# Second layer's experts on ranked tiles of 128 chosen rows, gathered by GpSimd beside the attention

### What is the reference?

```python
def _L1_ffn_ref(x, W_qkv, b_qkv, W_gate, b_gate, W_experts, b_experts):
    ...
    attn_out = jnp.einsum('bhqk,bkhd->bqhd', attn, v).reshape(B, S, D)
    gate = jax.nn.softmax(x @ W_gate + b_gate, axis=-1)
    top_g, top_i = jax.lax.top_k(gate, 2)
    combine = jnp.sum(jax.nn.one_hot(top_i, E) * top_g[..., None], axis=2)
    expert_out = jnp.einsum('bsd,edf->bsef', x, W_experts) + b_experts
    moe_out = jnp.einsum('bsef,bse->bsf', expert_out, combine)
    return attn_out + moe_out
...
h = _layernorm(x) * (1 + cb) + sb
x = x + gb * _L1_ffn_ref(h, ...)
```

### Which lines change?

The projection no longer runs the experts. It ranks the chosen rows of each batch by expert, so that every tile of 128 rows belongs to one expert (at most 40 tiles of a batch), and GpSimd scatters the normed rows to those places in DRAM. Tiles are loaded two at a time (an item), turned, modulated, multiplied in plain float32 by the weights that a register picks, and stored. The items of batch 0 run between the first maxima, those of batch 1 after them. In the attention GpSimd gathers each token's two results and two bias rows, and combines and adds them to x. The projection's loops are unrolled. The diff without the removed lines of `project_layer1_ffn`, which are printed above:

```diff
@@ softmax_attention, GpSimd
-                for k in range(SLOTS * D // P // ZEROS):
+                for k in range(B * ROWS_B * D // P // ZEROS):
             if last:
+                pool.wait_ge(rows_set, 4)
+                for i in range(B * GPB):
+                    b, tile = i // GPB, i % GPB * TPG
+                    xs = m.x[:, i * TPG:(i + 1) * TPG]
...
+                    for k in range(2):
+                        for t in range(TPG):
+                            for part, (src, at, n_rows) in enumerate(((io.tile_out, m.get_at, B * ROWS_B), (io.b_exp, m.expert, E1))):
+                                nc.gpsimd.indirect_dma_start(
+                                    out=got[:, part, k, t], out_offset=None, in_=src,
+                                    in_offset=bass.IndirectOffsetOnAxis(ap=at[:, b, k, tile + t:tile + t + 1], axis=0),
+                                    bounds_check=n_rows - 1, oob_is_err=False).then_inc(got_in, 16)
+                    pool.wait_ge(got_in, (i + 1) * 16 * 4 * TPG)
+                    nc.gpsimd.tensor_tensor(got[:, 0], got[:, 0], got[:, 1], ALU.add).then_inc(got_step, 1)
...
+                    nc.gpsimd.tensor_tensor(got[:, 0], got[:, 0], share, ALU.mult).then_inc(got_step, 1)
...
+                    nc.gpsimd.tensor_tensor(got[:, 0, 0], got[:, 0, 0], got[:, 0, 1], ALU.add).then_inc(got_step, 1)
...
+                    nc.gpsimd.tensor_tensor(got[:, 0, 0], got[:, 0, 0], m.gates[:, 1, 1, b].unsqueeze(1).broadcast_to([P, TPG, D]),
+                                            ALU.mult).then_inc(got_step, 1)
...
+                    nc.gpsimd.tensor_tensor(xs, xs, got[:, 0, 0], ALU.add).then_inc(got_step, 1)
@@ project_layer1_ffn
+TILES, ITEM = 40, 2
+ITEMS_B = TILES // ITEM
+ROWS_B = TILES * P
...
+        ITEMS, RING = B * ITEMS_B, 4
+        MAX_FIRST = 7
@@ SyncE, after the stores of the groups (and the loads of keys and queries among them)
+            for r in range(2):
+                sync.wait_ge(stored[r], N // 2 * 16 * 4 * NPART)
+            for i in range(RING):
+                load(i)
+            for i in range(ITEMS):
+                if i == ITEMS_B + RING:
+                    store_shift(sync, io, ai, 0, 0)
+                sync.wait_ge(y_copied, i + 1)
+                sync.dma_start(by_item(io.tile_out)[i], y[:, i % RING]).then_inc(item_stored[i % RING], 16)
+                if i + RING < ITEMS:
+                    load(i + RING)
@@ GpSimd
+            for b in range(B):
+                pool.wait_ge(put_ready, b + 1)
+                pool.wait_ge(z_ready, (b + 1) * TPB)
+                for k in range(2):
+                    for t in range(TPB):
+                        nc.gpsimd.indirect_dma_start(
+                            out=io.slot_rows, out_offset=bass.IndirectOffsetOnAxis(ap=m.get_at[:, b, k, t:t + 1], axis=0),
+                            in_=z_all[:, b * TPB + t], in_offset=None,
+                            bounds_check=B * ROWS_B - 1, oob_is_err=False).then_inc(rows_put[b], 16)
@@ TensorE
+            def turn_item(i):
+                pe.wait_ge(item_loaded[i % RING], 16 * (i // RING + 1))
+                if i >= 2:
+                    pe.wait_ge(shift_ready, (i - 1) * KH)
...
+                for t in range(ITEM):
+                    for half in range(KH):
+                        last = nc.tensor.transpose(rT_ps[:, i % 2, half, t * P:(t + 1) * P], rows[:, i % RING, t, half * P:(half + 1) * P], m.ident[:])
+                last.then_inc(turned, 1)
+            def product(i):
...
+                c = i % ITEMS_B * ITEM
+                experts = [pe.value_load(which[0:1, b, c + t:c + t + 1], min_val=0, max_val=E1 - 1) for t in range(ITEM)]
+                pe.wait_ge(shift_ready, (i + 1) * KH)
+                if i >= 2:
+                    pe.wait_ge(y_copied, i - 1)
+                for t in range(ITEM):
+                    for kh in range(KH):
+                        last = nc.tensor.matmul(out_ps[:, i % 2, t], slot_hT[:, i % 2, kh, t * P:(t + 1) * P],
+                                                w_exp[:, kh, ds(experts[t] * D, D)], start=(kh == 0), stop=(kh == KH - 1))
+                last.then_inc(out_ready, 1)
+            def item(i):
+                if i == 0:
+                    turn_item(0)
+                if i + 1 < ITEMS and (i + 1) % ITEMS_B:
+                    turn_item(i + 1)
+                product(i)
+            def beside(k):
+                if k == 1:
+                    count(1)
+                if k >= MAX_FIRST and (k - MAX_FIRST) % 2 == 0 and (k - MAX_FIRST) // 2 < ITEMS_B:
+                    item((k - MAX_FIRST) // 2)
+            for n in range(N):
+                gate(n)
+                queries_keys(n)
+                if n == GPB:
+                    count(0)
+                if n + 1 < N:
+                    turn_normed(n + 1)
+                project_values(n)
+            pe.wait_ge(lo_ready, N * 4)
+            first_maxima(nc, pe, ai, qk_ps, beside)
+            turn_item(ITEMS_B)
+            for i in range(ITEMS_B, ITEMS):
+                item(i)
@@ ScalarE: shift_item is two activations of 128x256 out of PSUM, copy_item one of 128x512
+            shift_item(0)
+            for i in range(ITEMS):
+                if i + 1 < ITEMS and (i + 1) % ITEMS_B:
+                    shift_item(i + 1)
+                copy_item(i)
+                if i + 1 < ITEMS and (i + 1) % ITEMS_B == 0:
+                    shift_item(i + 1)
@@ VectorE, in each group: gate logits, norm, low parts of queries and keys, values; and
+                if n == GPB:
+                    choose(0)
+                if n == N - 1:
+                    choose(1)
...
+                if n == GPB:
+                    positions(0)
+                    experts_of_tiles(0)
...
+            def beside(k):
+                if k == 1:
+                    positions(1)
+                    experts_of_tiles(1)
+            take_first_maxima(nc, dve, ai, qk_ps, beside)
```

More of the change, by code:

```diff
@@ new lines, in project_layer1_ffn @@
+        hot, ones = sb("hot", [P, B, S + 1, E1], BF16), sb("ones", [P, P], BF16)
+        steps, tile_no, up_to = sb("steps", [P, STEPS_E]), sb("tile_no", [P, TILES]), sb("up_to", [P, E1, E1])
+        over, cum, place = sb("over", [P, E1, STEPS_E]), sb("cum", [P, E1, E1]), sb("place", [P, S, E1])
+        n_tiles, end, first = sb("n_tiles", [P, E1]), sb("end", [P, E1]), sb("first", [P, E1])
+        spot = sb("spot", [P, S])
+        past, which_f, which = sb("past", [1, TILES, E1 - 1]), sb("which_f", [1, TILES]), sb("which", [1, B, TILES], I32)
@@ L1787, in project_layer1_ffn @@
+        item_loaded, item_stored = [sem(f"item_loaded{r}") for r in range(RING)], [sem(f"item_stored{r}") for r in range(RING)]
+        turned, shift_ready, out_ready, y_copied = sem("turned"), sem("shift_ready"), sem("out_ready"), sem("y_copied")
+        by_item = lambda dram: dram.rearrange("(i t p) d -> i p t d", t=ITEM, p=P)
+        MAX_FIRST = 7
         block = ctx.enter_context(nc.Block())
@@ L1795, in _, with store_parts @@
[L1795 to L1800, removed]
+            def store_parts(n, b, q):
+                for a in range(4):
+                    sync.wait_ge(lo_ready, n * 4 + a + 1)
+                    for part, (dram, row0) in enumerate((((io.q_hi, 0), (io.q_lo, NSHIFT)), ((io.k_hi, 0), (io.k_lo, 0)))[a // 2]):
+                        dst = dram[ds(b, 1)].rearrange("a h c t -> (a h) c t")[a % 2 * NHH:(a % 2 + 1) * NHH, row0:row0 + HD, ds(q * G, G)]
+                        sync.dma_start(dst, parts[:, n % 2, a, part].bitcast(F32)).then_inc(stored[n % 2], 16)
@@ new lines, in load @@
+            def load(i):
+                if i % ITEMS_B == 0:
+                    sync.wait_ge(rows_put[i // ITEMS_B], 16 * S)
+                sync.dma_start(rows[:, i % RING], by_item(io.slot_rows)[i]).then_inc(item_loaded[i % RING], 16)
+            for r in range(2):
+                sync.wait_ge(stored[r], N // 2 * 16 * 4 * NPART)
[8 more added lines that the diff above has]
+                    load(i + RING)
@@ L1802, in _ @@
+            for r in range(RING):
+                sync.wait_ge(item_stored[r], 16 * (ITEMS // RING))
+            sync.wait_ge(v_stored, N * 16 * NHG)
         @block.gpsimd
@@ L1804, in _ @@
             nc.gpsimd.memset(va[:].rearrange("p t (h c) -> p (t h) c", c=AUG)[:, :, HD:AUG], 1.0).then_inc(ones_set, 1)
-            pool.wait_ge(ones_set, 1)
+            nc.gpsimd.memset(ones[:], 1.0).then_inc(ones_set, 1)
+            nc.gpsimd.memset(hot[:, :, S], 0.0).then_inc(ones_set, 1)
+            pool.wait_ge(ones_set, 3)
             set_shift_rows(nc, ai.k[0], ai)
[L1808 to L1827, removed]
@@ L1830, in _, with turn_normed @@
+            for b in range(B):
+                pool.wait_ge(rows_put[b], 16 * S)
         @block.tensor
         def _(pe):
[L1832 to L1839, removed]
+            def turn_normed(n):
+                if n > 0:
```

(186 more changed lines are left out.)

203 lines of the change are left out of this document (101 added, 102 removed).

### Where does the old version spend its time?

One profiled execution on the slowest core, in us unless ns is written; L12 is line 12 of the kernel. 1 busy time (PEld: TensorE's weight loads), 2 busy tenths in 40 slices (PEclk: granted clock), 3 DMA queues, 4 the chain that ended last, 5 costly groups with the idle time before them and its releaser, 6 DMA issues. The chain is left out here.

```text
span 3709.2 us, 75100 instructions
## 1 busy us (share of the span) xinstructions
PE 3489.4 (94%) x29966; PEld 1629.5 (44%) x29968; DVE 3143.5 (85%) x4192; ACT 2535.3 (68%) x4683; POOL 357.4 (10%) x270
## 2 busy tenths in 40 slices
PE   9899999999999998586898899889999999999997
PEld 5433333333333334465776677533333333333332
DVE  8899999999999992424676677899999999999992
ACT  3188888888888886232332233168888888888887
POOL 4410000000000000322221121100000011000001
PEclk9699999999999999798999899789999999999999
DMA  9452020221202003152000324121220212202001
GB/s 256 121 137 37 14 43 14 38 35 21 41 15 37 18 6 120 58 165 86 28 23 12 91 57 103 42 42 23 34 37 18 38 43 59 38 14 43 14 15 45
DMA packets 278686, 193.17 MB, mean 52 GB/s; under 512 B 202541, under 2 KB 233686, under 8 KB 273968
## 3 DMA queue, kind: packets, MB, share of 16 engines
q1 hardware_dynamic: 268880, 158.40, 19.8%
q0 software_dynamic: 8544, 29.43, 2.3%
q10 hardware_dynamic: 960, 1.11, 0.1%
HBM read 107.54 MB, written 81.79 MB: 51 GB/s over the span
## 5 line engine op out<-in xcount | busy, mean ns | idle before, releaser
L857 ACT ACTIVATE att_l_probs<-att_l_s_ps 128x512 f32<-128x512 f32 x4096 | 2214.1, 595 | 300.7 <-PE att_l_s_ps L787 234.9
L873 DVE TENSOR_REDUCE att_in_part_max<-att_l_max_ps 128x2 f32<-128x1024 f32 x1952 | 2328.0, 1217 | 9.6 <-PE att_l_max_ps L775 9.1
L802 PE MATMUL att_l_o_ps<-att_l_probs,att_l_v_sb 128*17 128x256 f32 x16384 | 1271.9, 385 | 2.1 <-ACT att_l_probs L857 1.0
L787 PE MATMUL att_l_s_ps<-att_in_q_sb,att_in_k_sb 50*128 50x512 f32 x2048 | 757.9, 446 | 9.0 <-DVE att_l_o_ps L890 9.0
L787 PE MATMUL att_l_s_ps<-att_in_q_sb,att_l_k_sb 50*128 50x512 f32 x2048 | 741.4, 447 | 0.1
L775 PE MATMUL att_l_max_ps<-att_l_k_sb,att_in_q_sb 50*128 50x512 f32 x2048 | 725.6, 444 | 0.0
L775 PE MATMUL att_l_max_ps<-att_in_k_sb,att_in_q_sb 50*128 50x512 f32 x1856 | 665.6, 448 | 0.0
L802 PEld LDWEIGHTS att_l_o_ps<-att_l_probs,att_l_v_sb 128*17 128x17 f32 x16384 | 278.4, 95 | 722.8 <-issue 380.7
L787 PEld LDWEIGHTS att_l_s_ps<-att_in_q_sb,att_in_k_sb 50*128 50x128 f32 x2048 | 311.4, 185 | 442.9 <-ACT att_l_probs L857 414.2
L787 PEld LDWEIGHTS att_l_s_ps<-att_in_q_sb,att_l_k_sb 50*128 50x128 f32 x2048 | 307.6, 184 | 434.1 <-ACT att_l_probs L857 398.9
L775 PEld LDWEIGHTS att_l_max_ps<-att_l_k_sb,att_in_q_sb 50*128 50x128 f32 x2048 | 291.3, 184 | 5.9 <-DVE att_in_part_max L873 5.9
(11 more groups left out here) (234 smaller groups left out, 2939.6 us busy)
## 6 DMA issues: line engine op xcount, KB each, us to landing
att_in_q_sb<-q_hi SPq DMA_DIRECT2D x256, 64.0 KB
att_in_q_sb<-q_lo SPq DMA_DIRECT2D x128, 72.0 KB
att_l_v_sb<-v_rows SPq DMA_DIRECT2D x16, 544.0 KB
att_in_k_sb<-k_hi SPq DMA_DIRECT2D x32, 256.0 KB, 9.9
att_l_k_sb<-k_hi SPq DMA_DIRECT2D x32, 256.0 KB, 10.1
slot_rows<-att_l_zeros POOLq DMA_DIRECT2D x8, 1024.0 KB, 13.6
att_rows<-att_l_o_div SPq DMA_DIRECT2D x256, 32.0 KB, 1.9
post_rows<-slot_rows SPq DMA_DIRECT2D x32, 256.0 KB, 2.9
```

Of the source, the lines that this page charges most:

```text
L787: nc.tensor.matmul(s_ps[:, c % SB], k_sb[j // GPB % 2][rows, pair, u * P:(u + 1) * P], q_sb[rows, j % QR, pair], start=True, stop=True).th ...
L802: last = nc.tensor.matmul(o_ps[32 * h:32 * h + AUG, cols], v_sb[:, j // GPB % 2, u, h * AUG:(h + 1) * AUG], probs[:, u % 2, h, cols], star ...
L857: nc.scalar.activation(probs[:, u % 2, h], s_ps[:, c % SB], ACT.Exp, scale=float(HD) ** -0.5).then_inc(exp_done, 1)
L873: nc.vector.reduce_max(part_max[:, j % 2, k], max_ps[:, r], AX.X).then_inc(slot_taken, 1)
```

### How long did it take before?

| | before |
|---|---|
| median of 3 runs | 3710.88 us (3710.09 to 3711.18) |
| profiled execution: its own time, its span | 3710.93 us, 3709.2 us |
| PE busy | 3489.4 us, 94% |
| DVE busy | 3143.5 us, 85% |
| ACT busy | 2535.3 us, 68% |
| POOL busy | 357.4 us, 10% |
| mean granted TensorE clock | 0.957 |

### What was expected?

TensorE was taken as the bound in the 310 us of projection and dense experts, TensorE and VectorE both nearly full in the attention. The sum -183 - 10 + 6 + 60 + 4 = -123 us gave 3588, predicted as 3590 us (3555 to 3635).

### What happened to the run time?

Run time went down by 1.9%.

| | before | after |
|---|---|---|
| median of 10 runs | 3709.66 us (3704.48 to 3711.18) | 3644.1 us (3610.33 to 3655.03) |
| ratio, 95% interval | | 0.9807 (0.9775 to 0.9838) |
| profiled execution: its own time, its span | 3710.93 us, 3709.2 us | 3657.11 us, 3655.3 us |
| PE busy | 3489.4 us, 94% | 3414.8 us, 93% |
| DVE busy | 3143.5 us, 85% | 3021.9 us, 83% |

The kernel is faster by 1.9%, 66 us, where 120 were forecast; the time lies above the range. The runs after are spread over 45 us, those before over 7. The profiled execution after took 13 us more than the median, so its trace shows a little more loss than the median has.

The account below looks back on a forecast made before the run.

Parts of the forecast that it names:

- -183 for the dense experts: Second layer's projection: dropping 768 three-part matmuls and 256 accumulations frees VectorE's 123.8 us busy and 59.6 us waiting, 183 us.
- -10 for the start: Start of the second layer's projection: loading and splitting the expert weights ahead of it goes away, about 10 us.
- +6 for the first items between the maxima: First maxima, 59 us: batch 0's twenty items ride where TensorE is busy only 37 us at clock 0.51, adding 6 us.
- +60 and +4 for the rest behind them: Behind the first maxima: the last twenty items stand alone at 3.0 us each, 60 us, plus 4 us to fill and drain.
- they hide: Attention: GpSimd's gathers and combining, 296 us over eight groups, stay far below 1,279 us and so add nothing.
- the way to the other side: Attention: saturated VectorE stalls whenever GpSimd and its gathers run, returning 296 us, ending near 3884 us; chance of slower 0.03.

### Why the forecast had the right side and missed the size

The main cause of the gain: the dense experts, 768 three-part matmuls and 256 accumulations, are gone from the projection. With no experts computed at all the kernel takes 3521.65 us against 3710.11 before, so they cost 188 us, and the ranked way costs 122 us instead. Of the forecast's gain about half came: GpSimd's long combining operations held VectorE up in the attention and cost 46 us of the profiled execution, and the first items between the maxima cost 34 us and not 6.

The forecast was 3590 us (3555 to 3635), from the sum -183 for the dense experts, -10 for the start, +6 for the first items between the maxima, +60 and +4 for the rest behind them, and 0 for the gathering and combining in the attention. It was measured at 3644.1. Step by step, in the profiled execution:

| step | forecast | measured |
|---|---|---|
| dense experts and start: first maximum at 2372.7, then 2178.5 us | -193 | -194 |
| first maxima with batch 0's items: 53.6, then 87.6 us from first to last | +6 | +34 |
| from there to the first exponential: 5.6, then 64.9 us | +64 | +59 |
| attention, first to last exponential: 1255.7, then 1301.4 us | 0 | +46 |

**Right: the dense experts' price.** It was read as the accumulations' busy time on VectorE, 123.8 us, plus the wait before them, 59.6 us. With no experts computed the first maximum came 197 us earlier than before, and the kernel was 188 us shorter; 193 had been forecast. That the forecast's -193 met the measured -194 is partly chance: TensorE's first transposes of the stage started only 6 us earlier (at 2049.3 instead of 2055.3 us) where 10 were forecast for the start, and the groups, with the ranking among them, gave 188 and not 183.

**Right: the second batch's items.** 60 and 4 us were forecast, 59 measured. The scatters were done in time: the last one started at 2224.5 us, and the maxima ended at 2267.

**Wrong: "they hide".** The forecast put the gathering and combining in the attention at nothing: it compared GpSimd's 296 us with the attention's 1,279 and named its stalling of VectorE only as the way to the other side, all or nothing. What happened lies between. GpSimd's combining operations run 2.4 to 4.6 us each; a cast, a two-input subtraction or a division of VectorE that starts within one does not end before it. A cast of 0.16 us took 3.78 and ended 0.03 us after GpSimd's operation. Only a few small operations meet this, eleven in the profiled execution, but VectorE has hardly any idle time there: before the change it was busy 364.8 of the attention's first 369 us. In the first 369 us after the change the casts, subtractions and divisions were busy 10.2, 6.2 and 10.4 us where their usual lengths give 5.6 in all, so 21 us went straight into the stall. Behind it VectorE waited, over the whole kernel, 32.9 us ahead of its reductions, nearly all for TensorE, where it had waited 9.6, another 23 us: TensorE had run dry, its granted clock fell to the 1.2 GHz level, and reductions came every 2.13 instead of 1.22 us. Together 44 of the 46 us.

The Trainium skill, SBUF — State Buffer, "SBUF: two separate sides", says of the port pair that VectorE and GpSimd share: "whichever ... starts first gets the pair for the whole instruction; the other fully blocks", and names as exposed VectorE's operations in a 2-port mode and, against a GpSimd operation that reads SBUF, those with two SBUF inputs. The trace agrees: the casts and the two-input operations ended 0.03 to 0.28 us behind GpSimd's, while the reductions out of PSUM, the row maxima (176 ns, at most 186) and the reciprocal (230 ns, at most 253) kept their length, though six row maxima and three reciprocals ran inside a GpSimd operation.

The cause is shown, not only argued. With the gathers kept and the combining dropped the kernel took 3618.2 us; with the combining kept and the gathers dropped 3638.4; with one wait that moves the same combining to where VectorE has no such operation 3617.9; with the combining cut into operations of 128x256, 3613.4, although GpSimd was then busy longer. The spread of the runs, 45 us over ten of the changed kernel, was 6 us over four of each of the last two. That it comes from how often the two engines meet in an execution fits this, as the fastest run of the changed kernel took 3610.33 us, but it is not shown: there is a trace of one execution only.

**Mis-sized: +6 for items between the maxima, measured +34.** That TensorE was busy only 37 of 59 us, at half clock, was taken as room. But at full clock a pair of maxima and an item take it 3.3 us (0.73 + 0.66 + 1.99), the pair's reductions VectorE only 2.4, and in the trace each next pair of maxima stands behind an item. TensorE was idle only 2.3 us from 2215 to 2267 us, and once, around the first item, whose load it waited for 4.8 us, VectorE waited 10.8 us. Twenty turns at 0.9 us and the 10.8 make 29 of the 34. With the items moved behind, the maxima took 58 us instead of 89 and the kernel 3642.1 instead of 3613.4 us: interleaving hides 26 of an item batch's 57 us, not 54.

With the combining cut into pieces the kernel is at 3613.4 us, inside the range; the 25 us that it is above the forecast's sum are nearly the 28 by which the first items were mis-sized.

### What carries over to other kernels?

Before work is given to an idle GpSimd, ask for the length of its single operations, not for their sum. Beside a saturated VectorE, cut them to a fraction of a microsecond, or start them by a semaphore in a stretch where VectorE has only operations that kept their length here, as those out of PSUM; one wait was worth 26 us, the cut 31. An idle share of TensorE measured at half clock and in small gaps is not room for other work of the same queue: sum the matmuls of one turn and set them against the turn of the engine it feeds.

### What did the hardware show unexpectedly?

- A stall of 3 to 6 us on VectorE cost about as much again (21 us in the stalls, 23 us of waiting for TensorE behind them): TensorE was busy 5.19 of 8 us, and then ran 15 us at granted clocks of 0.50 and 0.54, the 1.2 GHz level.
- 128 indirect gathers issued by GpSimd, 1.00 us each with 0.30 between them, cost the attention nothing that shows: with them alone it took 1258.9 us from first to last exponential, with no GpSimd work for the experts 1260.6. They do hold a cast, a little: with the combining moved to another place, four casts that started late in a gather took 0.27 to 0.40 us instead of 0.16, until 0.02 us before its end.
- Filling the gaps between the maxima kept TensorE's clock up: 0.86 with the items between them, 0.52 without, and the maximum matmuls then took 785 ns instead of 445 at no cost, as VectorE set the pace: it was busy 58.6 of the 59 us.
